# Softmax attention: two-tensor forms on VectorE, a later turn of the maxima, and one group of value products per two steps

## The edit

Three things. On VectorE the first and third cut of the maxima, a scaling and a copy, and the normalisation of x are written as `scalar_tensor_tensor`; the four tiles of a normalisation fall in one step instead of two. The turn of the maxima and its copy move from the end of step -3 to after tile 1 of step -2, the DMA from tile 0 to tile 2. The value products of two steps stand in one group after tile 2 of the odd step (`VALUES_AT`), instead of a group after tile 3 of each step; the first projection and the values' projection move to after tile 4, and the copies, the subtraction on GpSimd and the addition of the values' bias move with them.

```diff
--- before.py
+++ after.py
@@ -422,9 +422,10 @@
                         .then_inc(low_done, 1)
 
                 def step(i, s):
-                    b = falls(i, s, 8, -12, NB)
-                    if b is not None:
-                        subtract_high(b, 1)
+                    for n in range(2):
+                        b = falls(i, s, 8, -13 + n, NB)
+                        if b is not None:
+                            subtract_high(b, n)
                     b = falls(i, s, 8, -11, NB)
                     if b is not None:
                         subtract_middle(b, 1)
@@ -452,9 +453,6 @@
                             .then_inc(masked, 1)
                         d3 = two[:, :, 896:1024]
                         pool.affine_select(out=d3, in_=d3, pattern=[[0, 2], [1, 128]], **tri).then_inc(masked, 1)
-                    b = falls(i, s, 8, -14, NB)
-                    if b is not None:
-                        subtract_high(b, 0)
                     b = falls(i, s, 8, -13, NB)
                     if b is not None:
                         subtract_middle(b, 0)
@@ -495,7 +493,15 @@
                                 src = bank[:, :]
                             act.activation(dst, src, ACT.Exp, scale=SCALE).then_inc(exp_done, 1)
                         u = falls(i, s, 4, -2, NU)
-                        if n == 0 and u is not None:
+                        if n == 1 and u is not None:
+                            act.wait_ge(max_turned, upto(i, 4, u + 1))
+
+                            act.wait_ge(max_stacked[(u - 1) % 2], upto(i, 32, 16 * ((u + 1) // 2)))
+                            if u == 0:
+                                act.wait_ge(ones_stacked, 16 * 4)
+                            act.activation(max_rows[:, :], misc_bf[0:PARTS * HL, 0:512], ACT.Copy)\
+                                .then_inc(max_rows_done, 1)
+                        if n == 2 and u is not None:
 
                             act.wait_ge(max_rows_done, upto(i, 4, u + 1))
                             act.dma_start(q_stack[u % 4][ROWS:MROWS, :, :], max_rows[:, :])\
@@ -508,7 +514,7 @@
                             act.activation(xn_t[:, b % 2, :], ps_misc[:, :], ACT.Copy).then_inc(xn_t_done, 1)
                         for m in range(2):
                             b = falls(i, s, 8, -14 + 2 * m, NB)
-                            if n == 3 - m and b is not None:
+                            if n == 4 - 2 * m and b is not None:
                                 act.wait_ge(qk_done, 2 * b + m + 1)
 
                                 act.wait_ge(low_done, 2 * b)
@@ -516,7 +522,8 @@
                                     act.wait_ge(stacked[f], upto(i, 2 * 16 * STACK_DMAS, 16 * STACK_DMAS * (b - 1)))
                                 act.activation(parts[:, b % 2, m, 0, :], ps_misc[:, :], ACT.Identity,
                                                bias=g.qk_bias[:, m:m + 1]).then_inc(qk_full_done, 1)
-                            if n == 4 - m and b is not None:
+                            b = falls(i, s, 8, -13 + m, NB)
+                            if n == 3 * m and b is not None:
                                 act.activation(qk_full[:, m, :], ps_misc[:, :], ACT.Identity,
                                                bias=g.qk_bias[:, m:m + 1]).then_inc(qk_full_done, 1)
                             b = falls(i, s, 8, -13 + 2 * m, NB)
@@ -532,15 +539,6 @@
                     if s == -11:
                         act.wait_ge(low_done, 2)
                         stack_keys(act, 0)
-                    u = falls(i, s, 4, -3, NU)
-                    if u is not None:
-                        act.wait_ge(max_turned, upto(i, 4, u + 1))
-
-                        act.wait_ge(max_stacked[(u - 1) % 2], upto(i, 32, 16 * ((u + 1) // 2)))
-                        if u == 0:
-                            act.wait_ge(ones_stacked, 16 * 4)
-                        act.activation(max_rows[:, :], misc_bf[0:PARTS * HL, 0:512], ACT.Copy)\
-                            .then_inc(max_rows_done, 1)
 
                 run(act, step)
 
@@ -592,14 +590,16 @@
                         dve.wait_ge(rows_reduced, upto(i, 2 * PP * 16, 2 * PP * PU * (u + 1)))
 
                         dve.wait_ge(max_turned, upto(i, 4, u))
-                        dve.tensor_scalar(cut(0), top, -1.0, None, ALU.mult).then_inc(max_step, 1)
+                        dve.scalar_tensor_tensor(out=cut(0), in0=top, scalar=0.0, in1=top,
+                                                 op0=ALU.mult, op1=ALU.subtract).then_inc(max_step, 1)
                     elif n == 1:
                         dve.wait_ge(max_step, upto(i, 16, 4 * u + 1))
                         dve.scalar_tensor_tensor(out=max_left[:, :, :], in0=top, scalar=-1.0, in1=cut(0),
                                                  op0=ALU.mult, op1=ALU.subtract).then_inc(max_step, 1)
                     elif n == 2:
                         dve.wait_ge(max_step, upto(i, 16, 4 * u + 2))
-                        dve.tensor_copy(cut(1), max_left[:, :, :]).then_inc(max_step, 1)
+                        dve.scalar_tensor_tensor(out=cut(1), in0=max_left[:, :, :], scalar=0.0, in1=max_left[:, :, :],
+                                                 op0=ALU.mult, op1=ALU.add).then_inc(max_step, 1)
                     else:
                         dve.wait_ge(max_step, upto(i, 16, 4 * u + 3))
                         dve.tensor_tensor(cut(2), max_left[:, :, :], cut(1), ALU.subtract).then_inc(max_step, 1)
@@ -635,21 +635,21 @@
                             for j in range(TILES):
                                 last = dve.bn_aggr(ln_mv[:, j, :], ln_stats[:, j, :])
                             last.then_inc(mv_done, 1)
-                        for half in range(2):
-                            b = falls(i, s, 8, -18 + half, NB)
-                            if b is not None and n < 2:
-
-                                j = 2 * half + n
-                                if j == 0:
-                                    dve.wait_ge(rstd_done, b + 1)
-
-                                    dve.wait_ge(xn_turned, b)
-                                last = dve.tensor_scalar(xn[:, j, :], x_slot(g, i, b)[:, j, :], ln_mv[:, j, 0:1],
-                                                         ln_rstd[:, j:j + 1], ALU.subtract, ALU.mult)
-                                if j == TILES - 1:
-                                    last.then_inc(xn_done, 1)
-                        b = falls(i, s, 8, -2, NB)
-                        if b is not None and n == 3:
+                        b = falls(i, s, 8, -18, NB)
+                        if b is not None and n < TILES:
+
+                            if n == 0:
+                                dve.wait_ge(rstd_done, b + 1)
+
+                                dve.wait_ge(xn_turned, b)
+                            last = dve.scalar_tensor_tensor(out=xn[:, n, :], in0=x_slot(g, i, b)[:, n, :],
+                                                            scalar=ln_mv[:, n, 0:1],
+                                                            in1=ln_rstd[:, n:n + 1].to_broadcast([128, C]),
+                                                            op0=ALU.subtract, op1=ALU.mult)
+                            if n == TILES - 1:
+                                last.then_inc(xn_done, 1)
+                        b = falls(i, s, 8, -1, NB)
+                        if b is not None and n == 0:
 
                             dve.wait_ge(v_done, upto(i, 2, b + 1))
 
@@ -724,7 +724,7 @@
                     last.then_inc(cols_scored, 1)
 
 
-                VALUES_AT = {(0, 3): (0, 3), (1, 3): (1, 2)}
+                VALUES_AT = {(1, 2): (0, 3, 1, 2)}
                 LAST_TILE = 2
 
                 def times_values(i, quad, j):
@@ -753,8 +753,23 @@
                             rows_tile(i, later, n)
                         if now is not None:
                             cols_tile(i, now, n)
+                        u = falls(i, s, 4, -2, NU)
+                        if n == 1 and u is not None:
+
+                            pe.wait_ge(max_step, upto(i, 16, 4 * u + 4))
+
+                            if u % 2:
+                                pe.wait_ge(xn_t_done, min(NB, (u + 5) // 2))
+                            else:
+                                pe.wait_ge(qk_full_done, min(4 * NB, 4 * (u // 2 + 2)))
+                            if u >= NU - 8:
+                                pe.wait_ge(y_norm_done, u - 2)
+                            for j in range(TILES):
+                                last = pe.transpose(misc_bf[0:PARTS * HL, 128 * j:128 * j + 128],
+                                                    max_parts[:, j].rearrange("p n h -> p (n h)"), g.ident_bf[:, :])
+                            last.then_inc(max_turned, 1)
                         b = falls(i, s, 8, -2, NB)
-                        if n == 2 and b is not None:
+                        if n == 4 and b is not None:
 
```

(17 more changed lines are left out.)

## The program it belongs to

```python
x = x + attn_a(layernorm(x), W, b)
# attn_a, 16 heads of 8:
qkv = einsum('btc,oc->bto', x, W) + b
att = einsum('bhtd,bhsd->bhts', q, k) / sqrt(8)
att = softmax(where(causal, att, -inf))
y = einsum('bhts,bhsd->bhtd', att, v)
```

## The kernel as it stood

| | |
|---|---|
| median of 3 runs | 1693.93 us (1690.62 to 1694.39) |
| profiled execution | 1696.03 us, its span 1694.3 us |
| TensorE, VectorE, ScalarE, GpSimd busy, share of the span | 93%, 72%, 54%, 21% |
| granted TensorE clock, mean | 0.975 |
| exponentials of L496 from 100 to 560 us | 500, five per step |
| weight loads of L817 (turn of the maxima) waiting for VectorE's L605, same stretch | 22.2 us in 25 waits |

### Profiler output for the unedited kernel

The page is one execution under the profiler, slowest core; times in us unless marked ns, Lnnn a source line. Parts: engine busy times, 40 slices in busy tenths (PEclk is TensorE's granted clock), DMA queues, the critical chain, the costliest instruction groups (busy, mean ns, idle before and its releaser), DMA issues. The chain is left out here.

```text
span 1694.3 us, 40708 instructions
## 1 busy us (share of the span) xinstructions
PE 1569.1 (93%) x14759; PEld 951.2 (56%) x14759; DVE 1220.4 (72%) x4249; ACT 906.8 (54%) x1458; POOL 360.1 (21%) x532
## 2 busy tenths in 40 slices
PE   1799999999999996999999799999999996999999
PEld 0344444444444442566665477777777774666665
DVE  2888899999899891787786356656666555777775
ACT  1276777777777664444443355555555552434443
POOL 3144454444455333000001000000000001000000
PEclk9899999999999998899999799999999998999999
DMA  3645544443444520000000000000000000000000
GB/s 66 112 74 89 89 63 68 69 72 67 69 62 69 74 31 2 1 1 0 0 0 0 1 2 2 3 2 2 3 2 3 2 2 2 1 25 0 25 25 26
DMA packets 59972, 50.97 MB, mean 30 GB/s; under 512 B 8108, under 2 KB 58268, under 8 KB 59804
## 3 DMA queue, kind: packets, MB, share of 16 engines
q1 hardware_dynamic: 57332, 47.06, 17.1%
q10 hardware_dynamic: 2472, 1.67, 0.6%
HBM read 5.87 MB, written 4.19 MB: 6 GB/s over the span
## 5 line engine op out<-in xcount | busy, mean ns | idle before, releaser
L574 DVE CUSTOM_DVE_ANT_0 probs<-ps_max,mask_neg 128x512 bf16<-128x512 f32 (+3 forms) x1024 | 449.1, 483 | 77.5 <-PE ps_max L678 77.0
L496 ACT ACTIVATE probs<-ps_exp 128x512 f32<-128x512 f32 x640 | 343.8, 601 | 153.3 <-PE ps_exp L702 151.1
L678 PE MATMUL ps_max<-k_stack,q_stack 72*128 72x512 bf16 (+3 forms) x1024 | 256.4, 315 | 25.5 <-DMA k_stack<-parts 16.7
L1335 DVE TENSOR_TENSOR l_attn<-l_ps_attn,causal 128x1024 f32<-128x1024 f32 x128 | 156.8, 1225 | 167.1 <-PE l_ps_attn L1433 167.0
L702 PE MATMUL ps_exp<-q_stack,k_stack 75*128 75x512 bf16 (+3 forms) x1024 | 247.4, 305 | 7.6 <-ACT probs L496 3.2
L968 ACT ACTIVATE f_silu<-f_ps_gate 128x512 f32<-128x512 f32 x160 | 95.7, 598 | 231.0 <-PE f_ps_gate L1115 230.6
L1101 PEld LDWEIGHTS f_ps_out<-w_down,f_hidden 128*128 128x128 f32 x1280 | 165.3, 192 | 55.2 <-issue 38.4
L678 PEld LDWEIGHTS ps_max<-k_stack,q_stack 72*128 72x128 bf16 x1024 | 84.2, 100 | 166.8 <-DVE row_max L574 79.1
L451 POOL TENSOR_SCALAR_AFFINE_SELECT probs<-probs 128x768 f32<-128x768 f32 x128 | 110.8, 866 | 308.7 <-ACT probs L496 308.7
L1101 PE MATMUL f_ps_out<-w_down,f_hidden 128*128 128x128 f32 x1280 | 171.6, 277 | 2.5 <-DVE x_all L1042 2.5
L1115 PE MATMUL f_ps_gate<-f_xn_t,w_gate 128*128 128x512 f32 x320 | 170.9, 617 | 0.0
(11 more groups left out here) (152 smaller groups left out, 2251.7 us busy)
## 6 DMA issues: line engine op xcount, KB each, us to landing
q_stack<-parts SPq DMA_DIRECT2D x288, 64.0 KB
k_stack<-parts SPq DMA_DIRECT2D x279, 64.0 KB
out_x<-x_all SPq DMA_DIRECT2D x3, 1024.0 KB, 5.1
x_all<-in_L_attn_a_x SPq DMA_DIRECT2D x3, 256.0 KB, 11.0
q_stack<-max_rows ACTq DMA_DIRECT2D x32, 24.0 KB
k_stack<-parts ACTq DMA_DIRECT2D x9, 64.0 KB
out_x<-x_all SPq DMA_DIRECT2D x1, 512.0 KB, 3.2
out_x<-x_all SPq DMA_DIRECT2D x2, 256.0 KB, 3.3
```

The source lines that it names most:

```text
L496: act.activation(dst, src, ACT.Exp, scale=SCALE).then_inc(exp_done, 1)
L574: return dve.tensor_tensor_reduce(summed_rows((PP * p + n) % 3)[:, col:col + w], bank[:, col:col + w], g.mask_neg[:, T - w:T], 1.0, LOWEST ...
L678: return pe.matmul(bank[:, col:col + 128 * (j + 1)], qs[0:ROWS, hl, 128 * j:128 * j + 128], ks[0:ROWS, hl, 0:128 * (j + 1)], start=True, s ...
L1335: dve.tensor_tensor(attn[:, u % 2, k].rearrange("p r j t -> p (r j) t"), ps_attn[:, :, :].rearrange("p r (j t) -> p (r j) t", j=TILES), g. ...
```

## Expected

VectorE's maxima, fed through three banks, were taken to bound the softmax stage, TensorE close behind. Forms 30 us plus later turn 5 less long group 20 gave 15, taken as 12 us: 1682 us, range 1663 to 1706 us.

## Timing with the edit

Slower: a run takes 1.3% more time than it did.

The changed kernel takes 1713.85 us (1711.88 to 1718.63, 4 runs), the kernel before 1692.28 us in the same comparison. The ratio is 1.0129, 95% interval 1.0107 to 1.0151: 21.6 us slower. The profiled executions took 1715.7 and 1696.03 us, with spans of 1714.0 and 1694.3 us.

The account below looks back on a forecast made before the run.

Parts of the forecast that it names:

- What bounds the stage: Softmax stage, about 590 us: VectorE's maxima, fed through three banks, set the pace, with TensorE close behind.
- The cost of the group: Merged value products in 64 odd steps: VectorE idles about 1.1 us each, 70 us, costing 20 us or so more.
- The strongest case that the prediction made against itself: Each merged group starves VectorE 1.42 us, 91 plus 16 us against 54: 1717 us; slower by over 0.2% given 0.24.
- The gain of the new forms: VectorE's two small cuts and normalisation in two-tensor form: 19 us from less GpSimd waiting plus 11 us, together 30 us.
- The later turn: Turning the maxima later removes a TensorE stall of 0.9 us per unit, 22.2 us in the stretch; counted some 5 us.
- The sum: Whole change in the softmax stage: 30 + 5 - 20 = 15 us gained or somewhat less, taken as 12 us.

## Looking back

### Why the prediction was wrong

The prediction was 1682 us, some 12 us faster, as 30 us from the new forms on VectorE plus 5 us from the later turn of the maxima, less 20 us for the long group of value products. The kernel became 21.6 us slower, outside the range of 1663 to 1706 us.

**The main cause of the slowdown is the grouping of the value products in the odd step.** With the group put back alone the changed kernel took 1692.02 us against 1691.85 us for the kernel before; with the group alone in the kernel before it took 1718.39 us against 1693.17 us. TensorE works through scores and value products in one program order, so in an odd step VectorE gets no new score tile for 2.82 us and the three banks hold less than that; it waits 54.0 us before the tile behind the group from 100 to 560 us, where it waited 2.9 us before. In the rest of the two steps TensorE can't make up for it: it may run three tiles ahead and then has to wait for VectorE. Its maxima products waited 15.5 us for VectorE's maxima in that stretch, against 3.2 us before and 8.3 us with the group put back.

A lower clock has a part in the changed kernel's time, and the runs don't separate how large. The granted clock from 100 to 560 us was 0.97 against 0.99 before, and where it was 0.50 the group took 4.49 us in place of 2.36. But it isn't the cause by itself: with the long group and the old turn the clock in that stretch was 1.00, and 485 exponentials fell in it, against 496 with the new forms alone, also at 1.00, and 500 in the kernel before.

**What bounds the stage: right.** The prediction held that VectorE's maxima set the pace, and the account closes on them. Its extra idle time of 20.9 us less its 4.7 us of saved work gives 16.2 us, and the last cut came 16.3 us later.

**The cost of the group: right in size, with the mechanism too narrow.** Forecast were 1.1 us of waiting per odd step and 20 us more than before; measured were 1.1 us and 20.9 us, a part of them under the lower clock, which the prediction didn't count on. And I put the cost down to the length of one group. Cut in two with two score tiles between, in the same step, that wait was gone and the kernel still took 1711.36 us. That crowding f32 work between few score tiles is what costs is my reading, and it isn't shown. The strongest case that the prediction made against itself, that each group starves VectorE for 1.42 us, came within 4 us in time (1717 us), and that is luck: the wait was 1.1 us, and the gain of 30 us that it let the loss overrun didn't exist.

**The gain of the new forms: this is the step that failed.** The prediction held that the first and third cut's 411 and 554 ns were mostly waiting for GpSimd that the two-tensor form escapes, because the neighbouring two-tensor cut took 182 ns, and that a normalised tile would fall from 428 to 250 ns. That they wait for GpSimd was right; that the form escapes it was wrong. The neighbour took 182 ns because it stood where GpSimd was idle: in the kernel before, one of 32 met a GpSimd mask and took 0.86 us. In the changed kernel a third cut that met GpSimd's subtraction took 1.13 us in its two-tensor form. With the new forms alone the kernel took 1697.38 us against 1691.85 us, and the two cuts took 464 and 552 ns; all cuts and the normalisation together took 68.3 us over the stage against 68.8 us. The term of 30 us was 5.3 us in the trace of the changed kernel, and that is position, since the cuts and the normalisation meet GpSimd at other moments: with the group alone and the old forms they became 10.7 us quicker. The normalisation isn't quicker alone either. Minimum, median and maximum of all 64, in ns, in the kernel before and after:

```profile
L647 DVE TENSOR_SCALAR xn<-x_all,ln_mv,ln_rstd x64: 334/344/589, 14.1 to 555.7; 128x128 f32<-128x128 f32 x64
```

```profile
L645 DVE SCALAR_TENSOR_TENSOR xn<-x_all,ln_mv,ln_rstd x64: 335/344/1030, 14.2 to 566.8; 128x128 f32<-128x128 f32 x64
```

The Trainium skill's "SBUF — State Buffer", section "Who interferes with whom", states both sides of this: a VectorE instruction in a two-port mode contends with GpSimd, and one "with two SBUF inputs contends with a GpSimd instruction that reads SBUF". The traces agree: the cast of the kernel before (up to 0.98 us) and the two-tensor form of the changed kernel (up to 1.13 us) both take longer beside a subtraction that reads SBUF, while a 512-column maximum, with one input in PSUM, took 0.68 us with or without GpSimd beside it. Which mode the cast ran in the trace doesn't show.

**The later turn: right in sign.** Forecast was a gain of 5 us. With the turn put back beside the long group the kernel took 1722.9 us, 9 us more than the changed kernel. The later turn's new DMA wait, 10.8 us against 2.2 us from 100 to 560 us, didn't outweigh that.

**The sum.** For the forms and the turn 35 us were forecast; without the group the rest of the change came to a loss of 0.2 us. The forms alone lost 5.5 us, and the later turn with the moved projections gave back 5.4 us (from 1697.38 to 1692.02 us, with intervals that just touch). The group then cost 21.8 us in the changed kernel and 25.2 us alone; in the changed kernel 3.3 us of that are a longer tail behind the last cut, which the prediction hadn't counted.

What stays open: why the two groups in one odd step are as slow as the one long group, since the profiled execution, the shortest of its four, shows hardly more VectorE waiting for scores than before; how much of the loss the lower clock adds; and where the new forms alone lose 5.5 us.

### What to carry to other kernels

When two engines feed each other through a few banks in program order, look at the work between one handover and the next and not only at sums per step: with the same products in two groups five tiles apart the kernel was some 20 us faster than with two tiles between them or with one group. Before an instruction's long mean is put down to its form, sort its records by what the neighbour engine did at the same moment; a short mean of another form may only mean that it stands elsewhere. An edit that moves work as well as rewriting it can make the old form quicker too; so change the form alone, in its old place, before a gain is put down to it. And price a known waiting pattern on its full number of occurrences: that term came out right here, where the gain set against it had no run behind it.

### What the runs showed of the hardware

- A 128x32 `scalar_tensor_tensor` from SBUF took 0.18 us alone and up to 1.13 us beside GpSimd's 1.16 us subtraction; a cast of the same size 0.17 us alone and up to 1.11 us (in the kernel with the group alone). At its old place the third cut took the same mean in either form, 554 and 552 ns. Maxima that read PSUM and one SBUF tensor were never lengthened (512 columns: a mean of 681 to 685 ns in every kernel).
- A 128x128 f32 normalisation took a median of 344 ns as `tensor_scalar` and as `scalar_tensor_tensor` with a broadcast second tensor; I had expected 250 ns from the 128-column maxima (283 ns).
- 32 f32 matmul records of value products took 2.36 us in one group against twice 1.28 us in two: joining them saves 0.2 us of TensorE time per two steps, far less than it costs in waiting.
- At a granted clock of 0.50 (1.2 GHz) the same 32 records took 4.49 us. The clock had fallen 1.4 us after the end of a 1.93 us wait of TensorE.
